# Two layers of conditioned attention and MLP on one core: the transfers that spread K moved to ScalarE's queue, and one multiplication put ahead of a subtraction

**Profile.** How to read it: one execution, slowest core, us unless ns; L and a number is a source line. 1 busy time by engine, 2 the same in 40 slices (tenths; PEclk the granted TensorE clock), 3 DMA queues, 4 the chain that set the end, 5 groups by cost and what they waited for, 6 DMA issues and landing times.

```text
span 241.9 us, 10097 instructions
## 1 busy us (share of the span) xinstructions
PE 229.8 (95%) x3871; PEld 172.3 (71%) x3871; DVE 172.9 (71%) x520; ACT 160.2 (66%) x397; POOL 154.6 (64%) x173
## 2 busy tenths in 40 slices
PE   5899799998999999999999999989999999999996
PEld 5776567876878777677666777855775766677775
DVE  6899969989899999557866666569899366642102
ACT  5479876777777666974665455898878666653340
POOL 4485755765857759768567676999994635553320
PEclk9999999999999999999999999999999999999999
DMA  6943335234155434435251222000000144432112
GB/s 192 327 144 102 109 86 155 100 105 155 51 164 190 146 119 112 129 124 161 74 170 52 80 87 87 3 3 5 0 3 3 45 128 126 129 104 83 41 46 87
DMA packets 26061, 24.33 MB, mean 101 GB/s; under 512 B 2864, under 2 KB 20016, under 8 KB 26032
## 3 DMA queue, kind: packets, MB, share of 16 engines
q1 hardware_dynamic: 25168, 21.70, 29.1%
q10 hardware_dynamic: 864, 2.24, 3.1%
HBM read 14.63 MB, written 7.73 MB: 92 GB/s over the span
## 4 chain that ended last, share of the span: by engine, by line
PE 75%; DVE 8%; DMA 4%; issue 4%; POOL 4%; SPq 2%; ACT 1%; DVEq 0%; POOLq 0%
PE y_trio L1356 23%; PE pair L1144 11%; PE bank L1144 6%; PE y_trio L1144 5%; PE bank L1363 3%; PE pair L1371 3%; PE bank L1112 3%; PE bank L1222 3%; PE pair L1192 3%; PE y_trio L1204 2%; PE y_trio L1397 2%; PE pair L1159 2%; PE y_trio L1243 2%; DMA Kx<-Ks 2%; DVE smax L646 2%
## 5 line engine op out<-in xcount | busy, mean ns | idle before, releaser
L1356 PEld LDWEIGHTS y_trio<-W,Kx 128*128 128x128 f32 x496 | 57.7, 192 | 6.9 <-issue 6.2
L1356 PE MATMUL y_trio<-W,Kx 128*128 128x128 f32 x496 | 58.1, 275 | 0.0
L890 ACT ACTIVATE xhat<-X,shift,rstd 128x128 f32 (+1 forms) x88 | 36.9, 485 | 30.1 <-POOL shift L385 30.1
L396 POOL TENSOR_TENSOR h<-hA,B 128x512 f32<-128x512 f32 x31 | 32.5, 1049 | 24.2 <-DVE hA L617 17.9
L383 POOL TENSOR_TENSOR rstd<-v_sb,minus_half 128x4 f32<-128x4 f32 x24 | 24.5, 1021 | 11.5 <-DVE v_sb L588 5.8
L1144 PE MATMUL pair<-h,W 128*128 128x512 f32 x62 | 29.2, 592 | 0.0
L404 POOL TENSOR_TENSOR Ss<-Sc,smax 128x512 f32<-128x512 f32 x16 | 16.8, 1050 | 17.7 <-DVE smax L646 17.6
L419 POOL TENSOR_TENSOR yG<-yG,gate 128x512 f32<-128x512 f32 x16 | 20.4, 1273 | 10.5 <-DVE yG L628 9.3
L421 POOL TENSOR_TENSOR X<-X,yG 128x512 f32 (+1 forms) x16 | 21.1, 1322 | 2.2 <-POOL yG L419 1.8
L636 DVE TENSOR_TENSOR X<-y_trio,xg 128x512 f32<-128x512 f32 x7 | 4.8, 692 | 24.0 <-PE y_trio L1356 24.0
L628 DVE TENSOR_TENSOR yG<-y_trio,row 128x512 f32<-128x512 f32 x16 | 10.8, 677 | 15.3 <-PE y_trio L1356 12.8
(11 more groups left out here) (172 smaller groups left out, 508.4 us busy)
## 6 DMA issues: line engine op xcount, KB each, us to landing
turned_scratch<-xT SPq DMA_DIRECT2D x12, 256.0 KB, 2.0
hTs<-turned_scratch SPq DMA_DIRECT2D x48, 64.0 KB, 2.0
values_scratch<-Vs SPq DMA_DIRECT2D x8, 288.0 KB, 2.2
Vx<-values_scratch SPq DMA_DIRECT2D x32, 72.0 KB
gate<-gates_scratch SPq DMA_DIRECT2D x8, 256.0 KB
gate<-gates_scratch SPq DMA_DIRECT2D x16, 128.0 KB, 3.0
out<-X SPq DMA_DIRECT2D x7, 256.0 KB, 2.3
Kx<-Ks SPq DMA_DIRECT2D x24, 64.0 KB, 1.9
```

The source lines that it names most:

```text
L396: pool.tensor_tensor(by_seq(h[:, p, :]), by_seq(hA[:, p, :]), B[:, seqs(gg)].unsqueeze(2).broadcast_to([P, GB, L]), ALU.add).then_inc(h_re ...
L890: last = act.activation(to, from_, ACT.Identity, bias=shift[:, p, t:t + 1], scale=rstd[:, p, t:t + 1])
L1356: last = pe.matmul(y[t][:, P * t:P * (t + 1)], gT[:, p, n, P * t:P * (t + 1)], w(f"W2_{phase // 2}", n), start=(n == 0), stop=(n == NC - 1))
```

**Timings so far.**

| what | before |
|---|---|
| time, median of 3 (lowest to highest) | 243.44 us (243.04 to 243.66) |
| the profiled execution's own time | 243.69 us |
| its span | 241.9 us |
| PE (TensorE matmul) busy | 229.8 us, 95% |
| DVE (VectorE) busy | 172.9 us, 71% |
| ACT (ScalarE) busy | 160.2 us, 66% |
| POOL (GpSimd) busy | 154.6 us, 64% |
| granted TensorE clock | full in all of 40 slices |

**Task.**

```python
tp = (silu(cond) @ Wt + bt)[:, None, :]
shift_msa, scale_msa, gate_msa, shift_mlp, scale_mlp, gate_mlp = split(tp, 6, axis=-1)
h = layernorm(x, g1, be1) * (1 + scale_msa) + shift_msa
q, k, v = (h @ Wqkv + bqkv) in 16 heads of 8
attn = softmax(einsum('blhd,bmhd->bhlm', q, k) * 8 ** -0.5)
x = x + gate_msa * (einsum('bhlm,bmhd->blhd', attn, v) @ Wproj + bproj)
h = layernorm(x, g2, be2) * (1 + scale_mlp) + shift_mlp
x = x + gate_mlp * (gelu(h @ W1 + b1) @ W2 + b2)
# layer 1: RMS norm, one head of 128, again an MLP of 512
```

**Modification.** The four transfers that spread K of groups 2 to 7 leave SyncE's program and are put into ScalarE's, at the end of each step, behind its copies of K and Q out of PSUM. Their waits stay the same: the copy of K must be done, and the scores that read the buffer before must be too. In step zero VectorE's multiplication of the turned rows of group 2 by the scale (`modulate(2, 0)`) is put ahead of the subtraction of the row maximum of group 1's first half (`subtract_max(1, 0)`).

```diff
@@ SyncE @@
-            def spread_k(g, p):
-
-                sp.wait_ge(k_moved, g + 1)
-                wait(sp, s_ready, 2 * g - 2)
-                for r in range(HQ):
-                    sp.dma_start(Kx[r:P:HQ, p, r, :], Ks[r:P:HQ, p, :]).then_inc(k_spread[p], 16)
-
             for g in range(1, NG):
                 spread_v(g, g % 2)
-                if g < NG - 1:
-                    spread_k(g + 1, (g + 1) % 2)
@@ VectorE, step zero of attention0 @@
                     row_max(1, 0, 0)
+                    modulate(2, 0)
                     subtract_max(1, 0)
-                    modulate(2, 0)
                     row_max(1, 0, 1)
                     turn(1, 0)
@@ ScalarE @@
+            def spread_k(g, p):
+
+                act.wait_ge(k_moved, g + 1)
+                wait(act, s_ready, 2 * g - 2)
+                for r in range(HQ):
+                    act.dma_start(Kx[r:P:HQ, p, r, :], Ks[r:P:HQ, p, :]).then_inc(k_spread[p], 16)
+
@@ ScalarE, attention0: step zero @@
                     move_k(2, 0)
                     move_q(2, 0)
+                    spread_k(2, 0)
                     return
@@ ScalarE, attention0: end of the other steps @@
                 if known(g, 0, NG - 2):
                     move_k(g + 2, p)
                     move_q(g + 2, p)
+                    spread_k(g + 2, p)
```

**Effect.** Slower: a run takes 1.5% more time than it did.

The changed kernel takes 247.16 us (246.26 to 248.03), against 243.51 us of the kernel before in the same comparison: ratio 1.0146, 95% interval 1.0119 to 1.0173. It is slower by about 3.65 us, or 1.5%, outside the range that was predicted. The profiled execution's span grew from 241.9 to 245.0 us. TensorE's busy time is the same (229.8 and 230.1 us), so the time went into its idle spans.

The account below looks back on a forecast made before the run. The prediction took TensorE to bound layer 0's attention. It summed -0.3 us (swap), -0.75 us (wait for spread K) and +0.5 us (issues on ScalarE) to about -0.6 us, giving 242.9 us, range 241.4 to 245.0.

Parts of the forecast that it names:

- TensorE bounds this stage: Attention of layer 0: TensorE works nearly without a gap, and the chain of waits leaves it in few places.
- The swap starts the keys of group 2 earlier, and little of it reaches the scores: Step zero, TensorE's 1.27 us idle for h of group 2: keys start some 0.6 us earlier, counted as 0.3 us gained.
- The wait for the spread K goes: TensorE's 1.2 us wait in steps one (0.4, already counted) and three (some 0.75): issuing from ScalarE's queue gains 0.75 us.
- The issues start beside the copy of Q and end 2.4 us later, so 0.1 us is lost in each of five steps, 0.5 us: ScalarE, end of steps: four issues of about 0.59 us delay the exponentials TensorE needs, costing 0.5 us in all.
- The strongest way to the other side: ScalarE: issues hold computation longer or can't overlap Q's copy; six steps each lose 0.69 us besides, about 247 us; slower: 0.22.

**Why the prediction was wrong.**

The main cause: the changed kernel is 3.65 us slower because ScalarE's next exponentials, for which TensorE waits, stand in its program behind the four issues of K's transfers and can't start until these are done (in one step the issues ended at 44.49 us and the first exponential began at 44.59). TensorE's wait for these exponentials went from nothing to 5.1 us. With the move alone the kernel took 247.41 us (ratio 1.0171) with 5.2 us of this wait; with only two of the four issues moved it took 243.06 us (0.9974) and the wait was gone; with the swap alone it took 243.18 us (0.9993).

- "TensorE bounds this stage" held: its busy time is the same, and the time follows its idle spans.
- "The swap starts the keys of group 2 earlier, and little of it reaches the scores" held: the wait for h fell from 1.27 to 0.24 us, and the keys began 1.08 us earlier, not 0.6. The 0.3 us given for it can't be seen in the time. With the swap alone the wait for the spread K in step one grew from 0.43 to 1.50 us.
- "The wait for the spread K goes" came: its 1.2 us are gone. How much of that is the earlier issue isn't shown, since in both steps concerned TensorE first waits 1.80 and 1.71 us for exponentials. With two of the four issues moved, 0.6 us of it stayed.
- "The issues start beside the copy of Q and end 2.4 us later, so 0.1 us is lost in each of five steps, 0.5 us" is the step that failed. The path was named rightly (issues, exponential, copy, exponential, weighing of the values); the term was 5.1 us and not 0.5, because two of its sizes were wrong. For three steps it was good: issues of 2.41, 2.41 and 2.42 us, and 0.20, 0 and 0.19 us lost. In the first three the four issues took 3.02, 3.35 and 3.78 us, and 1.80, 1.23 and 1.71 us were lost.
- The first wrong size is the time of four issues. The prediction took the median of 24 issues (594 ns) four times. The same view gave a longest of 1265 ns, and the timeline of the kernel before had the long ones in its first steps already, on SyncE: four issues at 31.45 us took 3.14 us, at 51.62 us 3.01 us, and from 60.55 us on 2.40 us each. There they cost TensorE at most the 0.43 and 0.74 us that it waited for K behind these two blocks. On ScalarE the three long blocks exceed 2.41 us by 0.61, 0.94 and 1.37 us, 2.9 us together.
- The second is the slack in step one. The prediction read it off one step, the second, and took it for all. In the kernel before, 4.17 us pass in step two from the start of the copy of Q to the weighing of the values, but 3.33 us in step one. In step one TensorE waited 1.22 us less than the four issues took in each of three kernels (3.02 and 1.80; 2.78 and 1.56 with the move alone; 3.19 and 1.97 with TensorE's loop written out). By that, issues of 2.41 us would have cost about 1.2 us there, and not 0.1 (an estimate from these three pairs).
- Why some issues are long: a block of TensorE's instructions is loaded while one of the four is in progress, and that one takes 1.17 to 1.99 us instead of 0.62. With TensorE's loop written out, so that loads come in later steps too, the four issues there grew from 2.41 and 2.42 to 3.86 and 3.68 us.
- The strongest way to the other side, "about 247 us if an issue holds ScalarE's computation for longer than I count, or can't run beside the copy of Q", gave the measured time by another sum, so the closeness of its number is luck. It reckoned with 0.69 us lost in each of six steps; the runs show 1.23 to 1.80 us in three steps and at most 0.20 in the others. Its first half came. Its second did not: the copy ran from 41.05 us and the first issue from 41.14.

How a load of another engine's instructions lengthens an issue stays open; the traces show that the two coincide, that such an issue ends shortly after the load does, and that adding loads adds long issues.

**What to carry to other kernels.**

ScalarE started its next instruction only when the issues ahead of it in its program were done, so put issues where the engine's next instruction has slack, and compare the slack of each step with the longest block of issues seen, not one step's slack with four times a median. Splitting the issues between two queues kept the earlier start of K at no price here, since two issues fitted into the slack (1.18 us against 1.22 in step one) and four did not. A wait that an edit takes away is worth only what the next wait behind it leaves: the 1.0 us by which the swap shortened one wait went to a longer wait for K's transfers.

**What the runs showed of the hardware that was not expected.**

Over the six traces, an issue of K's transfers overlapped a load of TensorE's instructions (queue 8) 23 times. The 15 that began at most 0.22 us ahead of the load, or during it, took 0.93 to 2.11 us, on SyncE and on ScalarE alike, and all ended 0.25 to 0.38 us after the load had ended. The eight that began 0.32 us or more ahead of it took 0.59 to 0.73 us, little or no longer than their neighbours. So with two issues on each queue, ScalarE's took 1.69 us (begun 0.17 us ahead of the load at 50.4 us) and SyncE's, at the same load, 0.59 us (begun 0.37 us ahead). Other transfers need not follow this: an issue for the gates at 47.58 us in the changed kernel, 0.09 us ahead of a load, took 0.54 us, as without one. The Trainium skill, Runtime: NRT & Kernel Launch, section "Terms", says that an engine's instruction memory is refilled in blocks of 16 KiB; the trace agrees for queue 8, which carried 18 packets with 0.29 MB. TensorE's loop of two steps ran its second and third pass without a load; written out, it had loads in every step, and the kernel took 256.59 us instead of 247.16.
